# Six segments instead of five, with other row products, stream pieces and denominator sums, in a masked graph attention kernel

### Which function is being tuned?

```python
# x: 8192 x 64, adj: 8192 x 8192 (int32), entity_embs: 8192 x 64, W: 64 x 64, a: 128 x 1
Wh, We = x @ W, entity_embs @ W
scores = (Wh @ a1)[:, None] + (We @ a2)[None, :]
e = jnp.where(scores > 0, scores, 0.2 * scores)
e = jnp.where(adj > 0, e, -9e15)
attention = softmax(e, axis=1)
h = elu(attention @ entity_embs + x)
out = layernorm(x + h, axis=-1)
```

### What was edited?

Segments of 2, 7, 8, 10, 15 and 23 tiles take the place of 2, 11, 12, 16 and 24, with new settings for each. ScalarE takes the relu of 45 tiles instead of 43. Row products serve 20 tiles instead of 18, and where both tiles of a pair have them they follow the scores of both tiles. GpSimd copies the guard row of one tile of segment 1. Seven pairs go through the adding DMA as before (one of them in segment 4), two through VectorE instead of five. The sums of earlier segments are added up inside the last one. The stream is cut into other and more pieces, and the second part of the entity terms begins at tile 27. Parts of the diff that these settings leave unused (`SPLIT`, `MERGED`) are cut.

```diff
-SEGMENTS = [2, 11, 12, 16, 24]
-ON_ACT = [0.46, 0.82, 0.7, 0.75, 0.42]
-LEADS = [1, 4, 6, 5]
-ROW_TILES = [2, 5, 6, 3, 2]
-T_TILES = [0, 25]
-T_AT = [0, 18]
+SEGMENTS = [2, 7, 8, 10, 15, 23]
+ON_ACT = [0.57, 0.92, 0.9, 0.7, 0.68, 0.42]
+LEADS = [1, 3, 4, 6, 5]
+FOLD_EARLY = [0, 0, 0, 1, 1, 0, 0, 0, 0]
+ROW_TILES = [4, 4, 5, 6, 2, 1]
+T_TILES = [0, 27]
+T_AT = [0, 22]
 T_BLOCK = 16
-CUTS = [8, 16, 18, 23, 25, 27]
-ENT_AFTER_PIECE = [0, 3]
+CUTS = [14, 18, 21, 23, 25, 28, 43, 51, 59, 60, 61, 64]
+ENT_AFTER_PIECE = [0, 1]
...
-BETA_AT = 2
+BETA_AT = 1
...
-JOIN_AT = 11
-ENT_SUM_AT = 59
+JOIN_AT = 13
+ENT_SUM_AT = 60
 LAG = 2
-ADDED_PAIRS = [[], [], [], [], [0, 1, 2, 3, 4, 7, 8]]
-ACCUMULATORS = [0, 0, 0, 0, 3]
-LATE_PAIRS = [0, 0, 0, 0, 4]
-SUMMED_PAIRS = [[], [], [], [0, 5, 6], [9, 10]]
+COPIED_TILES = [0, 1, 0, 0, 0, 0, 0, 0, 0]
+ROWS_TOGETHER = True
+ADDED_PAIRS = [[], [], [], [], [1], [0, 1, 2, 3, 4, 7]]
+ACCUMULATORS = [0, 0, 0, 0, 2, 3]
+LATE_PAIRS = [0, 0, 0, 0, 0, 4]
+SUMMED_PAIRS = [[], [], [], [], [], [5, 9]]
 SUM_LAG = 3
+SUMS_UP_AT = 7
...
+            def copy_rows(s):
+
+                pool.wait_ge(beta_row_made, s + 1)
+                first = FIRST[s] + ROW_TILES[s]
+                for half in range(HALVES):
+                    at = 2 * P // 4 + half * P // 4
+                    row = beta_row[at:at + 1, s % 2, :].rearrange("p (o n) -> p o n", o=1)
+                    nc.gpsimd.tensor_copy(mask[GUARD_ROW:GUARD_ROW + 1, first:first + COPIES[s], half_cols(half)],
+                                          row.broadcast_to([1, COPIES[s], BANK])).then_inc(row_copied[s], 1)
...
             def score(k, u):
...
-                if k == FIRST[s]:
-                    pe.wait_ge(beta_row_made, s + 1)
-                if k == FIRST[s] + ROW_TILES[s]:
+                if COPIES[s] and k == FIRST[s] + ROW_TILES[s]:
+                    pe.wait_ge(row_copied[s], HALVES)
+                if k == FIRST[s] + ROW_TILES[s] + COPIES[s]:
                     pe.wait_ge(beta_in[s], 16 * HALVES)
...
+            def add_row(k, u):
+
+                s, slot = SEG[k], u % Z_SLOTS
+                if k == FIRST[s]:
+                    pe.wait_ge(beta_row_made, s + 1)
+                for half in range(HALVES):
+                    at = (2 + half) * P // 4
+                    mm = pe.matmul(z[:, slot, half], ones_bf[at:at + 1, :], beta_row[at:at + 1, s % 2, :],
+                                   start=False, stop=True, skip_group_check=True)
                 mm.then_inc(z_made, 1)
...
+                        rows_last = ROWS_TOGETHER and together == 2 and by_row(q) and by_row(q + 1)
                         for i in range(together):
                             score(q + i, u + i)
+                            if by_row(q + i) and not rows_last:
+                                add_row(q + i, u + i)
+                        if rows_last:
+                            add_row(q, u)
+                            add_row(q + 1, u + 1)
                         scored += together
                         weigh_until(scored - LAG)
+                        if q <= FIRST[S - 1] + SUMS_UP_AT < q + together:
+                            add_up_sums(range(S - 1))
                     if q + 1 == KT:
-                        add_up_sums()
+                        add_up_weighed()
+                        add_up_sums([S - 1])
...
-            begin = [0] + [FIRST[s + 1] - LEADS[s] + 1 for s in range(S - 1)]
+            begin = [0] + [FIRST[s + 1] - LEADS[s] - FOLD_EARLY[s] + 1 for s in range(S - 1)]
+            guard_at = [FIRST[s + 1] - LEADS[s] + 1 for s in range(S - 1)]
             for k in range(KT):
                 s = max(q for q in range(S) if begin[q] <= k)
...
-                if k == begin[s] and s > 0:
-                    make_guard(s)
+                if k in guard_at:
+                    make_guard(guard_at.index(k) + 1)
...
-                if s + 1 < S:
+                if s + 1 < S and k + 1 > begin[s] and (s == 0 or k >= guard_at[s - 1]):
```

More of the change, by code:

```diff
@@ L37 @@
 GUARD_STEPS = 4
-BETA_AT = 2
+BETA_AT = 1
 EVICT_AT = 1
 SUMS_AT = 4
-JOIN_AT = 11
-ENT_SUM_AT = 59
+JOIN_AT = 13
+ENT_SUM_AT = 60
 LAG = 2
-ADDED_PAIRS = [[], [], [], [], [0, 1, 2, 3, 4, 7, 8]]
-ACCUMULATORS = [0, 0, 0, 0, 3]
-LATE_PAIRS = [0, 0, 0, 0, 4]
-SUMMED_PAIRS = [[], [], [], [0, 5, 6], [9, 10]]
+SPLIT = [False, False, False, False, False, False, False, False, False]
+COPIED_TILES = [0, 1, 0, 0, 0, 0, 0, 0, 0]
[4 more added lines that the diff above has]
+SUMMED_PAIRS = [[], [], [], [], [], [5, 9]]
 SUM_LAG = 3
+MERGED = False
+SUMS_UP_AT = 7
 def entity_tiles(n_entities):
@@ L84, in build_program @@
     assert S <= FIRST[2]
-    WITH_ROW = [s for s in range(S) if ROW_TILES[s] < SEGMENTS[s]]
+    COPIES = [max(0, min(COPIED_TILES[s], SEGMENTS[s] - ROW_TILES[s])) for s in range(S)]
+    WITH_COPIES = [s for s in range(S) if COPIES[s]]
+    WITH_ROW = [s for s in range(S) if ROW_TILES[s] + COPIES[s] < SEGMENTS[s]]
     assert HALVES == 2 and 2 * F == P and RB == 2 * CB
@@ L122, in build_program @@
     SUMS_MADE = {k: sum(1 for q in SUMMED if q <= k and q != FIRST_SUMMED[SEG[q]]) for k in SUMMED}
+    SUMS_MADE_IN_ALL = len(SUMMED) - sum(1 for k in FIRST_SUMMED if k < KT)
+    READY = [max(k for k in ADDED + SUMMED if SUM_OF[k] == q) + (5 if q < ADDING_SUMS else 0) for q in range(len(SUM_SEG))]
+    MERGE = sorted([q for q in range(len(SUM_SEG)) if SUM_SEG[q] == S - 1], key=lambda q: READY[q]) if MERGED else []
     TURNS = [sum(1 for k in ADDED if SUM_OF[k] == q) for q in range(len(SUM_SEG))]
@@ L244, in build_program @@
         adj_in = [sem(f"adj_in{q}") for q in range(len(PIECES))]
+        row_copied = [sem(f"row_copied{s}") for s in range(S)]
         beta_in = [sem(f"beta_in{s}") for s in range(S)]
@@ L382, in _ @@
             for s in WITH_ROW:
-                first = FIRST[s] + ROW_TILES[s]
+                first = FIRST[s] + ROW_TILES[s] + COPIES[s]
                 sp.wait_ge(beta_row_made, s + 1)
@@ L411, in _ @@
                 pool.dma_start(mask[:, at:end, :], adj[c, :, i:i + end - at, :]).then_inc(adj_in[q], 16)
+            def copy_rows(s):
[6 more added lines that the diff above has]
+                                          row.broadcast_to([1, COPIES[s], BANK])).then_inc(row_copied[s], 1)
+            for s in WITH_COPIES:
+                copy_rows(s)
             def add_probs(k):
@@ L468, in keep_beta_row @@
                     act.wait_ge(z_made, FIRST[s - 2] + ROW_TILES[s - 2])
+                    if s - 2 in WITH_COPIES:
+                        act.wait_ge(row_copied[s - 2], HALVES)
                     if s - 2 in WITH_ROW:
@@ L593, in spread_beta, with by_row @@
                 mm.then_inc(beta_spread, 1)
+            def by_row(k):
+                return k < FIRST[SEG[k]] + ROW_TILES[SEG[k]]
             def score(k, u):
                 s, slot = SEG[k], u % Z_SLOTS
-                by_row = k < FIRST[s] + ROW_TILES[s]
-                if k == FIRST[s]:
-                    pe.wait_ge(beta_row_made, s + 1)
-                if k == FIRST[s] + ROW_TILES[s]:
+                if COPIES[s] and k == FIRST[s] + ROW_TILES[s]:
+                    pe.wait_ge(row_copied[s], HALVES)
+                if k == FIRST[s] + ROW_TILES[s] + COPIES[s]:
                     pe.wait_ge(beta_in[s], 16 * HALVES)
@@ L611, in score @@
                                    mask[:, k, half_cols(half)], start=not BY_ACT[k], stop=True, skip_group_check=True)
[L612 to L617, removed]
+                if not by_row(k):
+                    mm.then_inc(z_made, 1)
+            def add_row(k, u):
[6 more added lines that the diff above has]
+                                   start=False, stop=True, skip_group_check=True)
                 mm.then_inc(z_made, 1)
@@ L646, in add_up, with add_up_sums @@
                 mm.then_inc(probs_used, 1)
-            def add_up_sums():
+            def add_up_sums(segments):
                 for q, s in enumerate(SUM_SEG):
-                    if q < ADDING_SUMS:
+                    if s not in segments or q in MERGE[1:]:
+                        continue
+                    if q in MERGE:
+                        pe.wait_ge(summed, SUMS_MADE_IN_ALL + len(MERGE) - 1)
+                    elif q < ADDING_SUMS:
                         pe.wait_ge(den_added[q], 16 * TURNS[q])
@@ L681, in turn_acc, with weigh_only @@
                 mm.then_inc(sums_turned, 1)
-            scored, weighed_tiles = 0, 0
-            def weigh_until(end):
+            scored, weighed_tiles, added_tiles = 0, 0, 0
+            def weigh_only(end):
                 nonlocal weighed_tiles
@@ L688, in weigh_until, with add_up_weighed @@
                     weigh(k)
-                for k in range(weighed_tiles, end):
+                weighed_tiles = max(weighed_tiles, end)
+            def add_up_weighed():
+                nonlocal added_tiles
+                for k in range(added_tiles, weighed_tiles):
```

(30 more changed lines are left out.)

### Where does the old version spend its time?

One profiled execution on the slowest core, in us unless ns is written; L12 is line 12 of the kernel. 1 busy time (PEld: TensorE's weight loads), 2 busy tenths in 40 slices (PEclk: granted clock), 3 DMA queues, 4 the chain that ended last, 5 costly groups with the idle time before them and its releaser, 6 DMA issues.

```text
span 192.0 us, 2789 instructions; the slowest of 8 cores (189.8 to 192.0 us)
## 1 busy us (share of the span) xinstructions
PE 144.8 (75%) x741; PEld 40.2 (21%) x741; DVE 145.0 (76%) x267; ACT 127.8 (67%) x132; POOL 33.9 (18%) x53
## 2 busy tenths in 40 slices
PE   1404360259999789978999999989999999999700
PEld 0103200112222222222222221232232222322300
DVE  3378697648898797697895799879845697984594
ACT  3002234067677899298699999989989997993210
POOL 7970000000000000000000000000488756400000
PEclk9999999999999999999999999999999999999955
DMA  3999999999999999999999930001279999990001
GB/s 38 208 184 166 163 176 213 239 178 179 166 179 177 177 171 173 177 168 166 173 186 172 175 75 5 0 2 9 111 254 191 199 199 195 196 191 3 0 2 55
DMA packets 6021, 27.32 MB, mean 142 GB/s; under 512 B 920, under 2 KB 1014, under 8 KB 4982
## 3 DMA queue, kind: packets, MB, share of 16 engines
q0 software_dynamic: 5040, 24.38, 70.9%
q1 hardware_dynamic: 822, 2.77, 5.8%
q10 hardware_dynamic: 144, 0.00, 0.0%
HBM read 36.49 MB, written 0.26 MB: 191 GB/s over the span
## 4 chain that ended last, share of the span: by engine, by line
PE 32%; DMA 20%; DVE 18%; issue 13%; ACT 10%; POOL 2%; another core or an unknown queue 2%; DVEq 1%; ACTq 0%; POOLq 0%
DMA mask<-adj 20%; PE acc L630 15%; PE z L610 8%; PE acc_den L644 4%; ACT probs L455 4%; DVE largest L834 4%; ACT z L448 4%; DVE mask L818 3%; POOL mask L411 2%; DVE t_raw L766 2%; DVE largest L762 2%; PE acc_den L657 2%; DVE probs L876 1%; ACT mask L455 1%
## 5 line engine op out<-in xcount | busy, mean ns | idle before, releaser
L448 ACT ACTIVATE z<-s_row,t 128x1024 f32<-128x1024 f32 x43 | 47.8, 1113 | 9.2 <-DVE t_max L854 6.9
L630 PE MATMUL acc<-probs,ent_sb 128*64 128x512 f32 x196 | 49.9, 619 | 0.4 <-ACT probs L458 0.4
L455 ACT ACTIVATE probs<-z,t 128x1024 f32<-128x1024 f32 x35 | 38.3, 1104 | 8.5 <-PE z L616 5.3
L610 PE MATMUL z<-mask,score_weights 128*128 128x512 bf16 x130 | 38.8, 395 | 5.0 <-ACT beta_row L471 2.3
L818 DVE TENSOR_SCALAR mask<-mask,w_col 128x1024 bf16<-128x1024 bf16 x65 | 28.6, 483 | 7.8 <-DMA mask<-adj 7.5
L834 DVE TENSOR_TENSOR largest<-largest,mask 128x2048 bf16<-128x2048 bf16 (+1 forms) x24 | 28.8, 1198 | 0.4 <-DVE mask L818 0.2
L876 DVE SCALAR_TENSOR_TENSOR probs<-s_row,t_neg,z 128x1024 f32<-128x1024 f32 x14 | 17.9, 1278 | 8.2 <-PE z L610 8.1
L417 POOL DMA_DIRECT2D mask<-mask x3 | 1.9, 623 | 124.0 <-ACT mask L455 124.0
L644 PE MATMUL acc_den<-probs,pick 128*5 128x512 f32 x156 | 20.7, 593 | 0.0
L458 ACT ACTIVATE probs<-probs,t_col 128x1024 f32<-128x1024 f32 x14 | 16.0, 1141 | 6.9 <-DVE probs L876 6.8
L630 PEld LDWEIGHTS acc<-probs,ent_sb 128*64 128x64 f32 x196 | 11.8, 139 | 23.6 <-issue 23.3
(11 more groups left out here) (117 smaller groups left out, 124.3 us busy)
## 6 DMA issues: line engine op xcount, KB each, us to landing
mask<-adj POOLq DMA_DIRECT2D x6, 1280.0 KB, 85.7
mask<-mask POOLq DMA_DIRECT2D x10, 512.0 KB, 6.1
mask<-adj POOLq DMA_DIRECT2D x5, 768.0 KB, 26.6
mask<-adj POOLq DMA_DIRECT2D x7, 512.0 KB, 37.9
mask<-probs POOLq DMA_DIRECT2D x4, 512.0 KB, 7.0
ent_sb<-ent SPq DMA_DIRECT2D x1, 1280.0 KB, 12.7
mask<-adj POOLq DMA_DIRECT2D x1, 1024.0 KB, 75.2
ent_sb<-ent SPq DMA_DIRECT2D x1, 800.0 KB, 7.1
```

The source lines that it names most:

```text
L448: nc.scalar.activation(scores(u % Z_SLOTS), s8_row[:], ACT.Relu, bias=t_8[:, k:k + 1]).then_inc(relu_made, 1)
L455: ins = nc.scalar.activation(probs_of(k), scores(slot), ACT.Exp, bias=t_2[:, k:k + 1])
L610: mm = pe.matmul(z[:, slot, half], score_weights[:], mask[:, k, half_cols(half)], start=not BY_ACT[k], stop=True, skip_group_check=True)
L630: mm = pe.matmul(acc[half * F:(half + 1) * F, :], ent_sb[:, k, :], probs_of(k)[:, half_cols(half)], start=(k == FIRST[s]), stop=(k == FIRS ...
```

### How long did it take before?

| | before |
|---|---|
| median of 3 runs | 194.91 us (194.62 to 196.03) |
| the profiled execution: time / span of its slowest core | 193.57 us / 192.0 us |
| spans of the 8 cores | 189.8 to 192.0 us |
| PE busy | 144.8 us (75%) |
| DVE busy | 145.0 us (76%) |
| ACT busy | 127.8 us (67%) |
| POOL busy | 33.9 us (18%) |
| DMA | 27.32 MB in 6021 packets |

### What did the forecast say?

TensorE was taken to set the pace from about 40 to 178 us. The sum was 194.9 - 6.3 + 1.8 + 2.9 + 0.6 = 193.9 us, less some 1.5 us for smoother feeding: 192.4 us, range 189.3 to 195.8.

### Faster or slower?

Faster: a run takes 1.1% less time than it did.

| | before | after |
|---|---|---|
| median of 6 runs each, in turns on one chip | 194.92 us | 192.71 us (191.96 to 193.71) |
| the profiled execution: time / span of its slowest core | 193.57 / 192.0 us | 192.26 / 190.6 us |
| PE busy | 144.8 us | 149.4 us |
| DVE busy | 145.0 us | 138.3 us |
| ACT busy | 127.8 us | 132.3 us |

The ratio after to before is 0.9891, with a 95% interval of 0.9857 to 0.9925: 2.2 us faster. On a second chip it came out at 0.9883 (0.9853 to 0.9914).

What follows compares the result with a forecast made beforehand.

Steps and rivals of the forecast that it cites:

- The start comes 6.3 us earlier: TensorE's first scores of segment 1, now seven tiles: start near 35 us instead of 41.30, some 6.3 us earlier.
- The later guards do not give it back: Guards of later segments: the early start stays, as the stream ends near 110 us and the last fold came at 124.8.
- The sixth segment costs 1.8 us: New TensorE work: one more turn of maxima (0.61 us), guard spread (0.62) and turn of sums (0.59), 1.8 us.
- The denominators cost 2.9 us, and the sixth partial sum 0.6 us: On TensorE: denominators of 47 instead of 41 tiles add 2.9 us, six partial sums instead of five add 0.6 us.
- Row products cost 1.2 us and putting them side by side gives it back: On TensorE: 20 instead of 18 tiles at 0.60 us add 1.2 us; pairs side by side should about return it.
- TensorE's idle time of 7 us between 40 and 180 us shrinks by 1.5 us: Smoother feeding of TensorE, idle about 7 us between 40 and 180 us, should return some 1.5 us.

Runs made afterwards that it cites:

- the kernel with the late start and six segments: The changed kernel with segments of 2, 11, 7, 7, 15 and 23 tiles and matching relu shares: 210.21 us, ratio 1.0897 to the kernel before.
- the kernel with pair 8 alone: The changed kernel with the seventh added pair moved from segment 4 (pair 1) to the last segment (pair 8): 193.18 us, ratio 0.997 to the kernel before.

### Why was the prediction right in sum and wrong in its terms?

Forecast were 192.4 us and a gain of over 1%; measured were 192.71 us and a ratio of 0.9891. **The main cause is the early start.** With the short first long segment, TensorE scores from 35.4 us instead of 41.3. With the fold of that segment held back by five more VectorE operations, so that the first score came at 41.1 us, and nothing else changed, the kernel took 196.58 us, a ratio of 1.017: 5.4 us more than the changed kernel. The net gain is only 2.2 us because TensorE has more to do behind its start: by the profiled executions, which differ by 1.4 us, the sixth segment, the slow first products and the larger share of denominators give 3.3 us back before the last guard row and 1.5 us behind it.

- *The start comes 6.3 us earlier.* Right in sum: 5.9 us by the timeline, and it is worth its length, as said. The way there was in part luck. The fold came at 30.5 us, about 1.4 us later than forecast (some 29 us, from 35 less the 5.9), as VectorE had to wait 1.2 us for the stream in between. From the fold to the first score it took 4.8 us and not 5.9, as the first scores no longer wait for the guard row.
- *The later guards do not give it back, since the stream ends long before the last fold.* Right for the kernel as changed: the delayed fold pushed the guard rows of the next segments by 6 us each, which it could not have done had they been waiting for the stream. But it holds for these sizes only. With segments of 2, 11, 7, 7, 15 and 23 tiles the kernel took 210.21 us: its first score came 9.2 us later than that of the changed kernel, and behind it TensorE idled 3.4 us more, since VectorE codes a segment only behind the guard of the one before, and seven tiles of other work do not cover the coding of fifteen.
- *The sixth segment costs 1.8 us.* Right as a size: TensorE's three groups of turns and spreads grew by 0.6, 0.5 and 0.5 us in the stretch ahead of the last guard row.
- *The denominators cost 2.9 us, and the sixth partial sum 0.6 us.* **This is the step that failed.** As TensorE's busy time it was too small: denominators went from 21.8 to 25.9 us, partial sums from 3.0 to 3.3. A pair takes 0.97 us, as the prediction had it, but the tile left over in a segment with an odd number of tiles takes 0.85 us by itself (1.82 us together with a pair), and there are three such segments now instead of one; another 0.4 us is a group among the slow first products. And as a price of the change it had the wrong sign. With the denominators divided as before in the otherwise changed kernel, TensorE had 28 products fewer and the time was 193.35 us, a ratio of 1.0019: 2.5 us more, not 3.5 us less. Behind its last guard row TensorE then idled 3.3 us, in the changed kernel 0.02. The seventh pair on the adding DMA ends two additions of 6.9 us each at 173.5 us, and the last products have to follow; with only that pair put back the kernel took 193.18 us, by the ratios 1.6 us more. With only three more pairs summed by VectorE it took 193.47 us, 2 us more. They spared TensorE 1.8 us behind the last guard row, but 0.7 us of it went into waits for ScalarE, and 1.7 us came on top as TensorE's own work: one more partial sum, 0.85 us, and 0.87 us for the last denominators, since the numbering of the sums then sends more of the products to the same two of four places, where they cannot run side by side.
- *Row products cost 1.2 us and putting them side by side gives it back.* The size is too large: 0.60 us for a tile is a row product among the slow first products, and later ones take 0.39 us. Side by side, TensorE's busy time for them fell from 7.9 to 7.2 us in spite of two tiles more. But with them apart again the ratio was 0.9893, the same.
- *TensorE's idle time of 7 us between 40 and 180 us shrinks by 1.5 us.* It went from 7.2 to 6.8 us, as the sums of its busy time over those stretches say. This term had no mechanism. Scores waited 3.9 us for a relu instead of 1.7, while waits for guard rows and folds fell by as much.
- *What was not in the sum*: TensorE's first products after its idle stretch take twice as long as later ones, and the earlier start puts more of them there. By their excess over the same groups later this cost 3.5 us instead of 2.3, about 1.2 us more.

That the sum came out within 0.3 us is partly luck. The start was well sized, and between its first score of segment 1 and its last product TensorE was busy 4.9 us more, where the sum had 5.3 us. But the 1.5 us of smoother feeding did not come, and the profiled executions, with 1.4 us between them, show less than the 2.2 us of the medians; what makes up that difference is open. The kernel that combines all of the change but the denominators ran at the time of before: the early start and the division of the denominators are worth something only together. What also remains open is about 1 us of the 2 us that VectorE's three additional pairs cost.

### What carries over to other kernels?

Where a pipeline starts late and then runs without a break, the first dependency is the place to shorten, and its worth is measured by delaying it in the kernel that already has it, not by undoing the sizes, which are tuned to each other. When work taken off a full engine brings nothing, follow the timeline to where it went before blaming another engine: here part of it became waits, and more of it came back as other work of the same engine, from one more partial sum and from sums that write to the same places one behind the other. Sums made by a slow DMA path should end well before the phase that needs them, or a lead won earlier is spent on waiting for them.

### What did the runs show of the hardware?

- After an idle stretch TensorE's products took twice as long for a while. In the timeline of the kernel after:

```profile
31.37 1.01 PE L609 MATMUL z<-ident_bf,largest 128*128 128x128 bf16 x8 [4.60 <-DVE largest L909]
...
38.15 3.68 PE L665 MATMUL acc<-probs,ent_sb 128*64 128x512 f32 x8
...
44.67 1.94 PE L665 MATMUL acc<-probs,ent_sb 128*64 128x512 f32 x8
```

  Eight weighings take 3.68 us at 38 us and 1.94 us at 45 us, with TensorE busy from 35.37 to 43.12 us without a gap, and the granted clock of that stretch is shown as 1.00. The Trainium skill, TensorE: Matmul & The Clock Gate, Part 1, says that the array runs at 1.2 GHz after idling and at 2.4 GHz once it has been busy for a while. The ratio of the durations agrees with that; the granted clock of these rows does not show it.

- Products can also slow down later. In the kernel with the late start and six segments, eight weighings at 74.81 us took 3.29 us after two waits of 0.54 and 1.24 us for ScalarE, and there the granted clock fell to 0.76 between 75 and 82 us.

- A DMA that adds 512 KB onto 512 KB in on-chip memory took 6.9 us from issue to landing near the end of the kernel with the denominators as before, and 6.3 and 6.9 us in the kernel with pair 8 alone. Two on the same sum follow each other, as the kernel makes them wait: 159.16 to 166.04 and 166.57 to 173.49 us.

- Eight products of denominators, which write few rows in four places of the partitions, take 0.97 us, and eight weighings, which write 64 rows in two places, 1.87 us, on operands of the same length. The gain comes from the four places: four products of denominators that go to only two of them take 0.85 us, nearly the time of eight. The order of the places sets the time: 28 such products took 3.53 us in the kernel after and 4.40 us with VectorE's three pairs more.
